# Householder steps: GpSimd scales the next column by both reciprocals, and the tail of a step is reordered

**Profile.** One profiled execution on the slowest core, in us unless ns is written; L12 is line 12 of the kernel. 1 busy time (PEld: TensorE's weight loads), 2 busy tenths in 40 slices (PEclk: granted clock), 3 DMA queues, 4 the chain that ended last, 5 costly groups with the idle time before them and its releaser, 6 DMA issues.

```text
span 1957.4 us, 25941 instructions
## 1 busy us (share of the span) xinstructions
PE 1373.9 (70%) x5346; PEld 1068.6 (55%) x5346; DVE 1516.6 (77%) x9492; ACT 752.3 (38%) x2159; POOL 212.9 (11%) x871
## 2 busy tenths in 40 slices
PE   4777777877777676767776133311669899999996
PEld 4666666666666666666665022200546657575845
DVE  5887887887888788888787999999966656565646
ACT  2333333333333333333332223322503556666565
POOL 2111111111111112111112100000030000000000
PEclk7555555555555555555555556555989999999998
DMA  5000000000000000000000000000000000000000
GB/s 144 1 1 1 1 1 1 1 1 1 2 1 1 1 1 1 1 1 1 1 1 1 1 0 1 1 1 0 1 1 0 1 1 22 0 22 0 6 16 22
DMA packets 13360, 12.66 MB, mean 6 GB/s; under 512 B 768, under 2 KB 10144, under 8 KB 13216
## 3 DMA queue, kind: packets, MB, share of 16 engines
q1 hardware_dynamic: 13216, 11.23, 2.1%
HBM read 7.03 MB, written 4.19 MB: 6 GB/s over the span
## 4 chain that ended last, share of the span: by engine, by line
DVE 55%; PE 36%; issue 5%; ACT 3%; DVEq 0%; POOL 0%; ACTq 0%; POOLq 0%
PE bank L1102 14%; PE bank L893 8%; DVE rowD L1470 4%; DVE wk L1307 3%; PE bank L852 3%; PE bank L1112 3%; DVE AE L1336 3%; DVE sc L1326 3%; DVE q L1484 2%; DVE xst L1264 2%; DVE sc L1233 2%; DVE sc L1290 2%; DVE sc L1353 2%; DVE sc L1321 2%; DVE H_row L1238 2%
## 5 line engine op out<-in xcount | busy, mean ns | idle before, releaser
L852 PE MATMUL bank<-ident,AE 128*128 128x128 f32 x383 | 148.4, 457 | 207.9 <-DVE AE L1336 200.1
L620 ACT ACTIVATE v_raw<-I_tile,AE,NB 128x1 f32<-128x1 f32 x382 | 133.7, 381 | 237.1 <-DVE NB L1240 237.1
L903 PE MATMUL bank<-AE,yc 128*128 128x2 f32 x764 | 203.8, 360 | 29.4 <-DVE yc L1264 12.9
L613 ACT ACTIVATE sc<-sc 128x1 f32<-128x1 f32 x254 | 51.5, 203 | 430.6 <-DVE sc L1290 430.6
L903 PEld LDWEIGHTS bank<-AE,yc 128*128 128x128 f32 x764 | 182.0, 319 | 64.0 <-DVE yc L1264 44.0
L893 PEld LDWEIGHTS bank<-AE 128*128 128x128 f32 x764 | 182.5, 319 | 58.9 <-DVE AE L1374 58.9
L893 PE MATMUL bank<-AE 128*128 128x2 f32 (+31 forms) x764 | 198.7, 382 | 8.6
L852 PEld LDWEIGHTS bank<-ident,AE 128*128 128x128 f32 x383 | 60.2, 198 | 229.4 <-DVE AE L1336 221.6
L986 PE MATMUL bank<-dx,pair_bf 128*128 128x448 bf16 (+1 forms) x54 | 26.2, 485 | 219.5 <-DVE dx L1436 219.5
L1250 DVE CUSTOM_DVE_ANT_0 xst<-AE,bank 128x256 f32<-128x256 f32 (+7 forms) x382 | 114.9, 326 | 55.5 <-PE bank L852 52.1
L907 PE MATMUL bank<-yc,I_tile 128*128 128x1 f32 x508 | 146.2, 357 | 12.6
(11 more groups left out here) (495 smaller groups left out, 3279.6 us busy)
## 6 DMA issues: line engine op xcount, KB each, us to landing
out_dram<-xs SPq DMA_DIRECT2D x16, 256.0 KB, 2.4
adj_sb<-in_adj_dram SPq DMA_DIRECT2D x1, 256.0 KB, 2.8
b_bc<-in_L_gnn_b_dram SPq DMA_DIRECT2D x2, 64.0 KB, 4.0
W1s<-in_L_gnn_W_dram SPq DMA_DIRECT2D x1, 64.0 KB, 2.5
W2s<-in_L_gnn_W_dram SPq DMA_DIRECT2D x1, 64.0 KB, 2.4
Wg0s<-in_L_gnn_Wg_dram SPq DMA_DIRECT2D x1, 64.0 KB, 2.3
Wg1s<-in_L_gnn_Wg_dram SPq DMA_DIRECT2D x1, 64.0 KB, 2.2
bg_bc<-in_L_gnn_bg_dram SPq DMA_DIRECT2D x1, 64.0 KB, 4.5
```

The source lines that it names most:

```text
L620: ins = nc.scalar.activation(v_raw[odd][:, t:t + 1], I_[:, t, lead:lead + 1], ACT.Identity, bias=AE[:, t, here_a(j):here_a(j) + 1], scale=nb)
L852: ins = nc.tensor.transpose(banks[j % 2][:, t * P:(t + 1) * P], AE[:, t, here_a(j):here_a(j) + 1].to_broadcast([P, P]), ident[:])
L903: ins = nc.tensor.matmul(banks[odd][:, N:N + 2], yc[odd][:, 0, t:t + 1].to_broadcast([P, P]), AE[:, t, place:place + 2], start=(t == t0), ...
```

**Old kernel.**

- time, median of 3 runs: 1958.2 us (1957.89 to 1959.94)
- the profiled execution: time, span: 1959.1 us, 1957.4 us
- busy in the span: VectorE, TensorE, ScalarE, GpSimd: 77%, 70%, 38%, 11%
- chain that ended last: VectorE, TensorE: 55%, 36%
- first and last start of L893 (the Householder steps): 32.3 us, 1060.0 us
- one step with two tiles, about 300 us in (L1250 to L1250): 299.62 to 304.30 us
- one step with one tile, about 800 us in (L1250 to L1250): 800.30 to 803.60 us
- granted TensorE clock, 160 to 1040 us: 0.50
- VectorE's idle time ahead of L1290, 100 to 500 us: 38.3 us in 84 steps, all for L893
- VectorE's idle time ahead of L1290, 600 to 1000 us: 11.2 us in 114 steps, 7.3 of it for L893

**Reference program.**

```python
deg = jnp.sum(A, axis=0) + jnp.sum(A, axis=1) - jnp.diagonal(A)
d_inv_sqrt = jnp.where(deg > 0, jax.lax.rsqrt(deg), 0.0)
L = jnp.diag(deg) - A
L_norm = d_inv_sqrt[:, None] * L * d_inv_sqrt[None, :]
_, U = jnp.linalg.eigh(L_norm)
agg = jnp.einsum('mn,bnd->bmd', U.T, features)
h = jax.nn.relu(agg @ W1 + b1)
out = h @ W2 + b2
return jnp.einsum('nm,bmd->bnd', U, out)
...
x = _layernorm(x + _L0_gnn_ref(x, adj, ...), axis=-1)
x = _layernorm(x + _L1_gnn_ref(x, adj, ...), axis=-1)
```

**Patch.** GpSimd, after `y_low`, waits for both reciprocals and computes `a_gain` = `a_low` x `rh` x `inb`. In steps with one tile it also computes `z_low` ahead of that; with two tiles `z_low` stays on VectorE. VectorE no longer computes the product of the reciprocals, `a_gain`, or (one tile) the product of that with `vy`. The order of VectorE's tail is now the same in both kinds of steps but for `z_low` and `vc`: `vy`, (`z_low`), next column, (`vc`), `vp`, w column; with one tile `vc` comes ahead of the next column, and `vp` behind it, where it stood ahead of it before. With one tile the lead column's product (L1307) moves from behind `twice` (L1233) to ahead of it. The reciprocal `inb` posts a semaphore of its own.

```diff
@@ GpSimd
                 nc.gpsimd.tensor_tensor(y_low[odd][:, ts], yc[odd][:, 0, ts], below[:, ts, lead],
                                         ALU.mult).then_inc(low_y_ready, 1)
+                pool.wait_ge(rh_ready, n)
+                pool.wait_ge(inb_ready, n)
+                if c0 >= P:
+                    pool.wait_ge(low_y_ready, n)
+                    nc.gpsimd.tensor_scalar(z_low[:, ts], y_low[odd][:, ts], sc[odd][:, 8:9], nudge[:, T - 1, lead + 1:lead + 2],
+                                            ALU.mult, ALU.subtract).then_inc(z_ready, 1)
+                pool.wait_ge(low_a_ready, n)
+                nc.gpsimd.tensor_scalar(a_gain[:, ts], a_low[odd][:, ts], sc[odd][:, 7:8], sc[odd][:, 8:9], ALU.mult,
+                                        ALU.mult).then_inc(gain_ready, 1)
                 pool.wait_ge(v_ready, n)
-                pool.wait_ge(rh_ready, n)
                 nc.gpsimd.tensor_scalar(v_half[odd][:, ts], v_raw[odd][:, ts], sc[odd][:, 7:8], 0.5, ALU.mult,
                                         ALU.mult).then_inc(vh_ready, 1)
@@ VectorE
                 dve.wait_ge(nb_ready, n)
-                hh.post(V.reciprocal(inb, nb))
+                V.reciprocal(inb, nb).then_inc(inb_ready, 1)
@@
                     def lead_column(place):
 
-                        t = place if t0 == 0 else 1
-                        if place < t0:
+                        t = place + t0
+                        if t == T:
                             return
@@
+                first_product()
+                at_vy = hh.n
                 if t0 == 0:
-                    dve.wait_ge(rh_ready, n)
-                    hh.wait(at_inb)
-                    hh.post(V.tensor_tensor(gain, rh, inb, ALU.mult))
-                    at_gain = hh.n
+                    dve.wait_ge(inb_ready, n)
                     low_part()
-                    dve.wait_ge(low_a_ready, n)
-                    hh.wait(at_gain)
-                    hh.post(V.tensor_scalar(a_gain[:, ts], low_a, gain, None, ALU.mult))
-                    first_product()
                     hh.wait(hh.n)
+                    dve.wait_ge(gain_ready, n)
                     next_column(a_gain[:, ts], vy)
                     lead_terms()
                     hh.wait(hh.n)
                     hh(V.tensor_scalar(vp, vc, nb, vy, ALU.mult, ALU.add))
                 else:
-                    first_product()
-                    at_vy = hh.n
-                    dve.wait_ge(rh_ready, n)
-                    hh.wait(at_inb)
-                    hh.post(V.tensor_tensor(gain, rh, inb, ALU.mult))
-                    low_part()
-                    at_low = hh.n
                     lead_terms()
-                    hh.wait(at_low)
-                    hh.post(V.tensor_tensor(gain, vy, gain, ALU.mult))
-                    at_gain = hh.n
-                    hh.wait(at_low + 1)
-                    hh.post(V.tensor_scalar(vp, vc, nb, vy, ALU.mult, ALU.add))
-                    dve.wait_ge(low_a_ready, n)
-                    hh.wait(at_gain)
-                    next_column(low_a, gain)
+                    hh.wait(at_vy)
+                    dve.wait_ge(gain_ready, n)
+                    dve.wait_ge(z_ready, j + 1 - P)
+                    next_column(a_gain[:, ts], vy)
                     hh.wait(hh.n)
+                    hh(V.tensor_scalar(vp, vc, nb, vy, ALU.mult, ALU.add))
```

More of the change, by code:

```diff
@@ L342, in spectral_lstm_kernel @@
                              "QT_saved").split(", ")]
+        inb_ready, z_ready, gain_ready = sem("inb_ready"), sem("z_ready"), sem("gain_ready")
         partner_ready = sem("partner_ready")
@@ L1281, in _ @@
                 ts = slice(t0, T)
-                nb, rh, inb, vy, vc, vp = NB[:, j:j + 1], *(sc[odd][:, c:c + 1] for c in (7, 8, 9, 10, 11))
+                nb, inb, vy, vc, vp = NB[:, j:j + 1], *(sc[odd][:, c:c + 1] for c in (8, 9, 10, 11))
                 ay, y_lead = (banks[odd][:, N + c:N + c + 1] for c in range(2))
@@ L1314, in _ @@
                     reflector(j, lead_column)
-                at_inb = hh.n
-                gain, low_a = sc[odd][:, 6:7], a_low[odd][:, ts]
                 def first_product():
```

**Outcome.** The kernel now needs 1.8% more time.

The changed kernel takes 1994.16 us (1993.74 to 1994.28), against 1959.07 us for the kernel before in the same session: ratio 1.018, 95% interval 1.016 to 1.019, so 35 us slower. The span of the profiled execution went from 1957.4 to 1991.7 us.

The account below looks back on a forecast made before the run. The 254 Householder steps were taken as one latency chain each, with nothing overlapping, so step gains or losses count nearly whole. 1958 - 49 (two-tile steps) + 26 (one-tile steps) = 1935 us; predicted 1936 us, between 1914 and 1956 us.

Parts of the forecast that it names:

- 49 us gained in the two-tile steps: 128 Householder steps with two tiles: next column and w column each start 0.38 us earlier, 128 x 0.38 = 49 us.
- 26 us lost in the one-tile steps: One-tile steps: w column 1.12 us behind the inverse instead of 0.94, lead column 0.09 more; 122 steps lose 26 us.
- the term for GpSimd's answer: Inverse of nb to next column, through GpSimd: 0.44 us with two tiles, 0.69 us with one tile (two instructions in series).
- the w column would move with the next column: Two-tile steps: w column follows the next column by the same instructions as before, so also comes 0.38 us earlier.
- a discount: One-tile steps: 0.21 of the 0.27 us loss let through, because TensorE's products no longer queue behind the transpose.
- vp behind the next column: One-tile steps: vp (0.27 us) follows the next column, so w starts about 0.12 + 0.27 + 0.04 = 0.43 us later still.
- The lead column ahead of `twice`: One-tile steps: lead column moves ahead of twice, so h waits out twice's 0.22 us unfilled, about 0.09 us more.
- The way to slower: GpSimd's start and hand-over cost 0.2 us more per instruction; two-tile gain 0.2, one-tile lose 0.5, about 1994 us; slower: 0.11.

**Why the prediction was wrong.**

**The main cause.** The kernel became 35 us slower because in the steps with one tile GpSimd got two instructions in series (z_low, then a_gain) ahead of the next column, and vp, which the w column needs, was moved behind that column. In a typical one-tile step the w column then starts 1.38 us after the inverse of nb ends instead of 0.94, and such a step on average takes 3.86 us instead of 3.41: 57 us lost over the one-tile steps, against 23 us gained in the steps with two tiles. With those one-tile steps alone put back as they were, the kernel took 1940.0 us, 21 us less than the kernel before. With only z_low back on VectorE and vp back ahead of the next column, and a_gain and the lead column's new place kept, it took 1936.2 us, 1.2% less than before, and the one-tile step was back at 3.40 us.

**What was forecast.** 1936 us (the terms sum to 1935), from 49 us gained in the two-tile steps and 26 us lost in the one-tile steps, the latter over 122 steps where there are 126. Both signs and both places were right, both sizes wrong: the gain was 23 us, the loss 57. That the kernel with z_low and vp put back took the forecast's 1936 us is a coincidence: it gained 23 us in the two-tile steps and lost nothing in the others.

**The two-tile steps.** The step that failed is the term for GpSimd's answer, from the inverse's end to the start of the next column. It was put at 0.09 us to react, 0.27 us of work and 0.08 us back, together 0.44 us; measured were 0.17, 0.34 and 0.10 to 0.11 us, together 0.62. That the w column would move with the next column was right: it starts 0.76 us behind it in the median two-tile step, before and after. So a step gained 0.18 us instead of 0.38. The 0.09 us are how y_low and v_half start in the kernel before (0.08 and 0.09 us after their producers), but these wait for other results; the work was read from v_half, which scales by one column and a constant (0.27 us), while a_gain scales by two columns (0.34). The Trainium skill, page "GPSIMD Engine Reference", section "3.1 Elementwise — side-by-side cycle accounting", names two software dispatch hops per GpSimd instruction where VectorE has one. No run here takes these hops apart. What the traces show is that z_low on one tile took 0.36 us as GpSimd's tensor_scalar and 0.21 us as VectorE's scalar_tensor_tensor.

**The one-tile steps.** The same term failed twice over here, since two such instructions are in series: 0.69 us were forecast from the inverse's end to the next column, 0.94 measured (0.17 to start, 0.34 until a_gain starts, 0.34 of work, 0.09 back). That is most of the missing 0.24 us per step. A smaller part was a discount: the forecast let only 0.21 of its 0.27 us through, as TensorE's products would no longer queue behind the transpose. From the w column to VectorE's reading of the norm it took 0.94 us before and 0.94 after on average, so nothing was absorbed. That vp behind the next column puts the w column 0.43 us behind it was right (0.44 in the median step). The lead column ahead of `twice` was put at 0.09 us; the way from the step's first reciprocal (that of the root) to the inverse grew by 0.05 us. Undoing this alone was not tried. On average over the one-tile steps the w column came 0.41 us later behind the inverse, and with these 0.05 us that is the whole 0.45 us of the step.

**The way to slower.** It was named as GpSimd costing more per instruction than the rows show, with two-tile steps gaining 0.2 us, one-tile steps losing 0.5, and a time of 1994 us. The steps gained 0.18 and lost 0.45, and the time was 1994.2 us. Its premise of 0.2 us more for each instruction fits the two-tile steps (0.18 us for one) and not the one-tile steps (0.25 us for two), so that its time was hit to the microsecond is in part luck. It deserved a far larger chance than 0.11, and the range (1914 to 1956 us) left it out. The forecast rested on one short GpSimd duration and one short reaction; the form of instruction and the hand-over that the change brought in were not in the trace.

**What the order of the tail did.** With vp alone put back ahead of the next column the kernel took 1976.7 us, half of the gain that its distance to the w column (0.31 us) promised, because v_half, which the w column needs and which is third in GpSimd's queue, then ended last: the w column started 0.13 us after it. With z_low alone put back on VectorE it took 1960.3 us. In that kernel the next column starts earlier than in the kernel before (0.64 us after the inverse instead of 0.81), and the step is still slower, because the w column starts later. In these steps it is the w column, not the next column, that the next norm waits for: in all eight kernels the norm is read 0.94 to 0.95 us after the w column starts, but between 1.08 and 1.39 us after the next column does (averages of the one-tile steps).

**What to carry to other kernels.**

In a chain of tiny instructions, moving one of them to another engine pays only if that engine's start, work and hand-over together fit under what the first engine still has to do; here one GpSimd instruction took 0.6 us from result to result and replaced 0.8 us of VectorE's work in two-tile steps, while two in series took 0.94 us against 0.81 in one-tile steps. Check every column that the next step waits for, since the one that ends last counts, and each instruction put in front of another on a queue delays that one too. When a whole sum rests on a short duration taken from another form of the instruction, give the case in which it comes out longer its full weight: here the way over GpSimd was 0.62 us where 0.44 were forecast, 40% more.

**What the runs showed of the hardware.**

- GpSimd's tensor_scalar on 128x1 or 128x2 had medians of 0.26 to 0.27 us with one scaling column and a constant (v_half), and of 0.34 to 0.37 us with two columns (a_gain, z_low). From start to start, the changed kernel's one-tile step shows 0.34 us from z_low to a_gain and 0.31 from a_gain to v_half. Whether the second column is the reason was not tried.
- GpSimd started 0.17 us after the end of the reciprocal that it waited for, but 0.08 to 0.09 us after y_low's and v_half's producers. The start did not come earlier when the waits for y_low and a_low, long met, were moved ahead of the wait for that reciprocal, or ahead of the waits for both reciprocals. It came 0.04 us later, and the kernel took 2004.7 and 2005.3 us in these two orders, 10.5 and 11.2 us more than the changed kernel. In both the wait that is met last stands last in the list ahead of GpSimd's first instruction, and in the changed kernel another, long met, stands behind it. Why that costs 0.04 us, and why the start takes 0.17 us and not 0.09, stays open. The Trainium skill, page "Perfetto Trace Analysis", section "GPSIMD Engine Instruction", says that the start shown for a GpSimd instruction is the moment its first processor begins to read, not the moment the wait is met; no run here splits the 0.17 us into these parts.
- Where VectorE stood waiting for a result of GpSimd, it started 0.03 to 0.13 us after the end shown: 0.09 to 0.11 us for the next column in the changed kernel, 0.03 for it and 0.13 for the w column with vp alone put back ahead.
